# State-space summary kernel: GpSimd's own count returns the row buffers, the front work of a block is cut finer and placed sooner, and the PSUM banks are split three and four

## The edit

- A row buffer may be loaded again once GpSimd has done its products with it (`b_wb_pool`), not once VectorE has used these products (`b_used`).
- The front work is cut finer: the normalization of a block's input into four pieces, and exp, ln and the correction term into four pieces of 448 columns each, where one instruction did 1792. TensorE's sum of channel group g waits for the pieces of g alone.
- All places are new and mostly earlier: the SiLU of the convolution at step 2 in place of 8, `dt` at 9 to 16 in place of 13 to 15, the last product `w3` at 20 in place of 23, and the pieces of TensorE in another order, with the convolution between the in-projections.
- PSUM: the front work has three banks in place of four, in an order of reuse that a table (REPLACES) gives; the decays have four in place of three. In block 0, `dt3` borrows the fourth bank of the decays, and the decays of step 1 wait for its release.

```diff
@@ -162,14 +162,28 @@
 
 
 
-BEFORE_ACT = [("xhat", -6), ("u", -3), ("xi0", 0), ("xi1", 1), ("xi2", 3), ("xi3", 4), ("xc0", 8), ("xc1", 8),
-              ("xc2", 8), ("xc3", 8), ("dt0", 13), ("dt1", 14), ("dt2", 14), ("dt3", 15), ("exp", 16), ("ln", 17)]
-BEFORE_PE = [("xT", -8), ("xi0", -2), ("xi1", -2), ("xi2", -2), ("xi3", -2), ("conv0", 0), ("conv1", 1), ("conv2", 3),
-             ("conv3", 4), ("xp", 10), ("dt0", 12), ("dt1", 12), ("dt2", 12), ("dt3", 12), ("sum0", 18), ("sum1", 19),
-             ("sum2", 20), ("sum3", 21)]
-BEFORE_DVE = [("xp", 12), ("near", 13), ("relu0", 14), ("relu1", 15), ("relu2", 15), ("relu3", 16), ("lg", 18),
-              ("later0", 20), ("w0", 20), ("later1", 21), ("w1", 21), ("later2", 22), ("w2", 22), ("later3", 23),
-              ("w3", 23)]
+BEFORE_ACT = [("xhat0", -16), ("xhat1", -15), ("xhat2", -14), ("xhat3", -13), ("u", -9), ("xi0", -6), ("xi1", -5),
+              ("xi2", -3), ("xi3", -1), ("xc0", 2), ("xc1", 2), ("xc2", 2), ("xc3", 2), ("dt0", 9), ("exp0", 9),
+              ("dt1", 10), ("exp1", 10), ("ln0", 11), ("dt2", 11), ("exp2", 12), ("ln1", 12), ("ln2", 13), ("dt3", 16),
+              ("exp3", 16), ("ln3", 17)]
+BEFORE_PE = [("xT", -12), ("xi0", -9), ("xi1", -8), ("conv0", -6), ("xi2", -6), ("conv1", -5), ("xi3", -4),
+             ("conv2", -3), ("conv3", -1), ("xp", 4), ("dt0", 7), ("dt1", 7), ("dt2", 7), ("sum0", 13), ("sum1", 14),
+             ("sum2", 15), ("dt3", 15), ("sum3", 19)]
+BEFORE_DVE = [("xp", 6), ("relu0", 9), ("relu1", 10), ("lg0", 10), ("relu2", 11), ("lg1", 11), ("lg2", 13),
+              ("later0", 14), ("w0", 14), ("later1", 15), ("w1", 15), ("relu3", 16), ("later2", 17), ("w2", 17),
+              ("lg3", 18), ("later3", 20), ("w3", 20), ("near", -8)]
+
+
+
+FIRST_ACT = ["u", *(f"xi{g}" for g in range(DG)), *(f"xc{g}" for g in range(DG)), *(f"dt{g}" for g in range(DG)),
+             *(f"exp{g}" for g in range(DG)), *(f"ln{g}" for g in range(DG))]
+FIRST_PE = ["xT", "xi0", "xi1", "conv0", "xi2", "conv1", "xi3", "conv2", "conv3", "xp", *(f"dt{g}" for g in range(DG)),
+            *(f"sum{g}" for g in range(DG))]
+
+
+REPLACES = {"xT0": "dt1", "xT1": "dt2", "xi0": "dt3", "xi1": "xT0", "conv0": "xT1", "xi2": "xi0", "conv1": "xi1",
+            "xi3": "xi2", "conv2": "xi3", "conv3": "conv0", "xp": "conv1", "dt0": "conv2", "dt1": "conv3",
+            "dt2": "xp", "dt3": "dt0"}
...
-        front_bank = [unit[2], bank[0], bank[1], bank[2]]
-        pdecay = [y_ps[0], y_ps[1], unit[0]]
+        front_bank = [bank[0], bank[1], bank[2]]
+        pdecay = [y_ps[0], y_ps[1], unit[0], unit[2]]
...
             return [what for _, what in sorted(todo, key=lambda t: t[0])]
 
 
-        pe_order = [(name, k) for k in range(NBLK) for name in
-                    ["xT", *(f"xi{g}" for g in range(DG)), *(f"conv{g}" for g in range(DG)), "xp",
-                     *(f"dt{g}" for g in range(DG)), *(f"sum{g}" for g in range(DG))]]
+        pe_order = [(name, k) for k in range(NBLK) for name in (FIRST_PE if k == 0 else [name for name, _ in BEFORE_PE])]
...
                   **{f"conv{g}": f"xc{g}" for g in range(DG)}, **{f"dt{g}": f"w{g}" for g in range(DG)}}
-        uses = [(name, k, half) for name, k in pe_order if name[:3] not in ("sum", "bia") for half in range(1 + (name == "xT"))]
-        pbank = {use: front_bank[n % 4] for n, use in enumerate(uses)}
-        before_use = {use: uses[n - 4] for n, use in enumerate(uses) if n >= 4}
-
+        pbank, before_use = {**dict(zip((("xT0", 0), ("xT1", 0), ("xi0", 0)), front_bank)), ("dt3", 0): pdecay[NDEC - 1]}, {}
+        for k in range(NBLK):
+            for use, last_ in REPLACES.items():
+                if (use, k) not in pbank:
+                    early = ("dt0", 0) if (use, k) == ("xi0", 1) else (last_, k - (last_[:2] == "dt" and use != "dt3"))
+                    before_use[use, k] = early
+                    pbank[use, k] = pbank[early]
...
                         early_k, early_n = divmod(g - NBROW, len(SENT))
-                        sp.wait_ge(*steps_used(early_k * NSTEP + (SENT[early_n] + 1) * NPAIR))
+                        sp.wait_ge(b_wb_pool, pool_done(early_k * NSTEP + (SENT[early_n] + 1) * NPAIR - 1))
                     sp.dma_start(pbrow[g % NBROW][:, :], pbrow_d[k % 2, n, :][None, :].to_broadcast([P, BLK]))\
                         .then_inc(b_rows_in[g % NBROW], 16)
...
@@ -643,16 +659,13 @@
 
             a_ = nc.scalar
             p = k % 2
-            pexp = plater[p][:, :, 0:BLK]
-            if name == "xhat":
+            if name[:4] == "xhat":
+                j = int(name[4])
                 act.wait_ge(*marked("small", sum(k >= n for n in SMALL_OF) - 1))
                 act.wait_ge(*px_in("xhat", k))
-                rows_ = px[px_of["xhat", k][0]]
-                for j in range(NTILE):
-                    t = k * NTILE + j
-                    last = a_.activation(rows_[:, j, :], rows_[:, j, :], ACT.Identity, scale=psm[:, 5, t:t + 1],
-                                         bias=psm[:, 7, t:t + 1])
-                last.then_inc(b_act, 1)
+                rows_, t = px[px_of["xhat", k][0]], k * NTILE + j
+                a_.activation(rows_[:, j, :], rows_[:, j, :], ACT.Identity, scale=psm[:, 5, t:t + 1],
+                              bias=psm[:, 7, t:t + 1]).then_inc(b_act, 1)
             elif name == "row":
                 act.wait_ge(*marked("bias", 0))
                 a_.activation(pbias[:, :], pwide[0:1, :], ACT.Copy).then_inc(b_act, 1)
...
@@ -684,17 +697,19 @@
                 g = int(name[2])
                 act.wait_ge(*marked(name, k))
                 if k:
-                    act.wait_ge(*marked("sum3", k - 1))
+                    act.wait_ge(*marked(f"sum{g}", k - 1))
+                z = pbank[name, k][:, 0:BLK]
+                a_.activation(plog[:, g, :], z, ACT.Abs, bias=dtb[:, g:g + 1]).then_inc(b_act, 1)
+            elif name[:3] == "exp":
+                g = int(name[3])
+                act.wait_ge(*marked(f"dt_act{g}", k))
                 if k >= 2:
                     act.wait_ge(*steps_used((k - 1) * NSTEP))
-                z = pbank[name, k, 0][:, 0:BLK]
-                a_.activation(plog[:, g, :], z, ACT.Abs, bias=dtb[:, g:g + 1]).then_inc(b_act, 1)
-            elif name == "exp":
-                act.wait_ge(*marked("dt_act3", k))
-                a_.activation(pexp, plog[:, :, :], ACT.Exp, scale=-1.0).then_inc(b_act, 1)
+                a_.activation(plater[p][:, g, 0:BLK], plog[:, g, :], ACT.Exp, scale=-1.0).then_inc(b_act, 1)
             else:
-                act.wait_ge(*marked("exp", k))
-                a_.activation(plog[:, :, :], pexp, ACT.Ln, bias=1.0).then_inc(b_act, 1)
+                g = int(name[2])
+                act.wait_ge(*marked(f"exp{g}", k))
+                a_.activation(plog[:, g, :], plater[p][:, g, 0:BLK], ACT.Ln, bias=1.0).then_inc(b_act, 1)
 
         def act_decay(act, s):
 
@@ -703,6 +718,8 @@
                 act.wait_ge(*marked(f"later{2 * h + 1}", k))
             if s == 0:
                 act.wait_ge(lora_deq, 4 + NLIN)
+            if s == 1:
+                act.wait_ge(*marked("w3", k))
             for j in range(2):
                 g, q = 2 * h + j, 2 * s + j
...
-                pe.wait_ge(*marked("ln", k))
+                pe.wait_ge(*marked(f"lg{g}", k))
+                pe.wait_ge(*marked(f"ln{g}", k))
                 pe.wait_ge(*marked(f"relu{g}", k))
                 pexp = plater[k % 2][:, g, 0:BLK]
                 parts = [(ident, pdrive[k % 2][:, g, :]), (ident, plog[:, g, :]), (ident, pexp), (negident, pcor[:, g, :])]
                 for n, (one, part) in enumerate(parts):
-                    last = t.matmul(pbank[f"dt{g}", k, 0][:, 0:BLK], one[:, :], part, start=(n == 0), stop=(n == 3))
+                    last = t.matmul(pbank[f"dt{g}", k][:, 0:BLK], one[:, :], part, start=(n == 0), stop=(n == 3))
...
-            elif name == "lg":
-                dve.wait_ge(*marked("exp", k))
+            elif name[:2] == "lg":
+                g = int(name[2])
+                dve.wait_ge(*marked(f"exp{g}", k))
                 if k:
-                    dve.wait_ge(*marked("sum3", k - 1))
-                v.tensor_scalar(pcor[:, :, :], plater[p][:, :, 0:BLK], 1.0, -1.0, ALU.add, ALU.add).then_inc(b_dve, 1)
+                    dve.wait_ge(*marked(f"sum{g}", k - 1))
+                v.tensor_scalar(pcor[:, g, :], plater[p][:, g, 0:BLK], 1.0, -1.0, ALU.add, ALU.add).then_inc(b_dve, 1)
             elif name[:5] == "later":
                 g = int(name[5])
                 dve.wait_ge(*marked(f"sum{g}", k))
```

More of the change, by code:

```diff
@@ L478, in program @@
         pe_steps = [what for _, what in pe_placed]
-        READER = {"xT": "u", "xp": "xp_sb", **{f"xi{g}": f"xi_sb{g}" for g in range(DG)},
+        READER = {"xT0": "u", "xT1": "u", "xp": "xp_sb", **{f"xi{g}": f"xi_sb{g}" for g in range(DG)},
                   **{f"conv{g}": f"xc{g}" for g in range(DG)}, **{f"dt{g}": f"w{g}" for g in range(DG)}}
```

(48 more changed lines are left out.)

4 lines of the change are left out of this document (2 added, 2 removed).

## The program it belongs to

```python
xi, z = split(layer_norm(x) @ in_proj_w)
xc = silu(causal_depthwise_conv4(xi) + conv_b)
dt, Bm, Cm = split(xc @ x_proj_w)             # 16, 16, 16 columns
dt = softplus(dt @ dt_proj_w + dt_proj_b)
A = -exp(A_log)                               # (512, 16)
def step(h, inp):                             # over all 2048 tokens
    h = exp(dt_t[..., None] * A) * h + dt_t[..., None] * B_t[:, None, :] * x_t[..., None]
    y = sum(h * C_t[:, None, :], axis=-1)
```

## Where the time went without the edit

| | |
|---|---|
| time, median of 3 runs | 1045.18 us (1041.98 to 1064.27) |
| the profiled execution | 1044.42 us, span 1042.6 us on core 0 |
| spans of the 8 cores | 1023.4 to 1042.6 us |
| busy, share of the span | VectorE 709.1 us (68%), TensorE 694.2 us (67%), ScalarE 592.5 us (57%), GpSimd 591.5 us (57%) |
| GpSimd's products, 192 of 2116 ns | 400.5 us, idle before them 233.0 us, of it 197.3 us put down to the DMA of `pbrow` |
| VectorE's multiply and sum, 512 of 621 ns | 309.7 us, idle before them 193.3 us, most of it put down to ScalarE's decays |
| ScalarE's decays, 512 of 626 ns | 313.5 us |
| ScalarE's exp and ln of the softplus, over 1792 columns at once | 1.69 us each, in the block from 312 to 390 us |
| DMA of one row into `pbrow` | 3.1 us from issue to landing |

### One profiled run, no edit

The page is one execution under the profiler, slowest core; times in us unless marked ns, Lnnn a source line. Parts: engine busy times, 40 slices in busy tenths (PEclk is TensorE's granted clock), DMA queues, the critical chain, the costliest instruction groups (busy, mean ns, idle before and its releaser), DMA issues. The chain is left out here.

```text
span 1042.6 us, 8845 instructions; the slowest of 8 cores (1023.4 to 1042.6 us)
## 1 busy us (share of the span) xinstructions
PE 694.2 (67%) x1956; PEld 367.8 (35%) x1956; DVE 709.1 (68%) x1735; ACT 592.5 (57%) x1075; POOL 591.5 (57%) x399
## 2 busy tenths in 40 slices
PE   1957976793794794794793794544064678687874
PEld 0324332231332331331341341221043566565653
DVE  1988248637857848847847847967779998885121
ACT  1232366656676666666666666657664866464433
POOL 1374545745576576576575575584876675462120
PEclk9968586575796796796796796756577879798888
DMA  6962001201111111111111111111021111110000
GB/s 152 219 195 72 19 27 34 56 26 37 44 45 37 59 31 37 56 33 37 54 35 37 36 36 37 31 54 34 18 81 41 52 50 32 53 49 0 1 1 20
DMA packets 44006, 51.28 MB, mean 49 GB/s; under 512 B 10542, under 2 KB 38514, under 8 KB 43954
## 3 DMA queue, kind: packets, MB, share of 16 engines
q1 hardware_dynamic: 40210, 50.55, 17.1%
q10 hardware_dynamic: 3744, 0.18, 0.3%
HBM read 49.90 MB, written 0.82 MB: 49 GB/s over the span
## 5 line engine op out<-in xcount | busy, mean ns | idle before, releaser
L640 POOL TENSOR_TENSOR pwb<-pdrive,pbrow 128x896 f32<-128x896 f32 x192 | 400.5, 2116 | 233.0 <-DMA pbrow<-before_rows 197.3
L841 DVE SCALAR_TENSOR_TENSOR pwb<-y_ps,pwb 128x448 f32<-128x448 f32 x342 | 204.2, 621 | 132.5 <-ACT y_ps L710 121.9
L710 ACT ACTIVATE y_ps<-plater,aneg 128x448 f32<-128x448 f32 x342 | 207.1, 626 | 82.2 <-DVE pwb L841 82.2
L841 DVE SCALAR_TENSOR_TENSOR pwb<-unit,pwb 128x448 f32<-128x448 f32 x170 | 105.5, 621 | 60.8 <-ACT unit L710 54.6
L710 ACT ACTIVATE unit<-plater,aneg 128x448 f32<-128x448 f32 x170 | 106.4, 626 | 38.7 <-DVE pwb L841 38.7
L1401 POOL TENSOR_TENSOR drive<-wx,rows 128x1024 f32<-128x1024 f32 x32 | 75.8, 2368 | 37.1 <-DVE unit L1574 32.6
L1574 DVE TENSOR_TENSOR_SCAN unit<-unit,drive 128x512 f32<-128x512 f32 x64 | 76.3, 1220 | 13.0 <-ACT unit L1154 10.2
L747 PE MATMUL bank<-pxi,pconv 128*128 128x448 f32 x192 | 76.8, 553 | 0.0
L832 DVE TENSOR_TENSOR pwb<-pdrive,unit 128x896 f32<-128x896 f32 x64 | 69.2, 1081 | 0.0
L755 PE MATMUL bank<-pxp,w_dt 16*128 16x448 f32 x48 | 39.1, 966 | 41.3 <-DVE pxp L798 41.3
L740 PE MATMUL bank<-pu,w_in 128*128 128x452 f32 x96 | 63.3, 800 | 4.2 <-ACT pu L665 4.2
(11 more groups left out here) (307 smaller groups left out, 1378.0 us busy)
## 6 DMA issues: line engine op xcount, KB each, us to landing
pbrow<-before_rows SPq DMA_DIRECT2D x96, 224.0 KB, 3.1
rows<-rows_scratch SPq DMA_DIRECT2D x32, 256.0 KB, 3.4
px<-in_before_dram SPq DMA_DIRECT2D x15, 448.0 KB
w_f<-in_L_attn_ffn_w_dram SPq DMA_DIRECT2D x2, 1024.0 KB
w_l<-in_L_ffn_qweights_dram SPq DMA_DIRECT2D x1, 1536.0 KB, 8.4
lora_scale<-in_L_ffn_scales_dram SPq DMA_DIRECT2D x2, 768.0 KB, 10.9
w_in<-in_L_attn_in_proj_w_dram SPq DMA_DIRECT2D x2, 512.0 KB, 7.6
w_qkv<-attn_in_proj_weight_dram SPq DMA_DIRECT2D x1, 768.0 KB
```

The costliest lines, as they stand in the source:

```text
L640: nc.gpsimd.tensor_tensor(dst, w, row, ALU.mult).then_inc(b_wb_pool, 1)
L710: nc.scalar.activation(pdecay[q % NDEC][:, 0:BLK], plater[k % 2][:, g, 0:BLK], ACT.Exp, scale=aneg[:, g, n:n + 1]).then_inc(b_decay, 1)
L841: v.scalar_tensor_tensor(pwb[s % NWB][:, j, :], pdecay[(2 * s + j) % NDEC][:, 0:BLK], 1.0, pwb[s % NWB][:, j, :], ALU.mult, ALU.mult, accu ...
```

## On the chip

New time over old: 0.9745, so faster.

With the change the kernel takes 1016.63 us, the median of four runs (1015.69 to 1019.88), against 1044.78 us before: ratio 0.9745, 95% interval 0.9712 to 0.9778. It is faster by 2.5%, a third of the forecast 80 us, and outside the forecast range of 925 to 1012 us. The profiled execution took 1019.88 us, with spans of 1005.4 to 1018.1 us. Some executions of any of these kernels fall into a slower state of the chip: the medians here are taken over all runs, the ratios and their intervals over the others alone.

The account below looks back on a forecast made before the run. It took in-order coupling of the engines, not one engine, to bound the eight blocks. Seven blocks saving 11 us each, 77 us, and perhaps 3 in the last gave 1045 - 80 = 965 us, range 925 to 1012.

Parts of the forecast that it names:

- What bounds the blocks: In the eight blocks, in-order coupling, not one engine: VectorE waits 18.3 + 3.3 us for decays behind ScalarE awaiting TensorE's front work.
- One smaller reading: GpSimd's 28.5 us idle in a block: 19.8 us for rows held by VectorE's stalls, 8.7 for the next block's last product.
- the step that failed: Several steps between each TensorE piece and its reader remove about 9 of VectorE's 12.5 us idle outside the SiLU gap.
- its other side: Three front banks make chains, TensorE at clock 0.76 delivers late, about 3 us a block lost: 1066 us; slower: 0.05.
- Seven blocks carry front work, set-up stays: Seven blocks save 11 us each, 77 us; the last may give 3; set-up and the core's own tokens stay.
- The SiLU gap: VectorE's 9.1 us gap at the SiLU shrinks only in part, to 5 to 6 us, saving about 3.
- The finer pieces: Four exps of 448 columns cost 0.8 us more than one; with ln and correction about 2 us a block given back.

## Review

### Why the prediction was right in its direction and wrong in its size

**What the forecast was.** It said 965 us, from 1045: the block's period would fall from 78.8 to about 67 us, mostly because TensorE would have finished each piece of front work when ScalarE came for it; seven blocks would gain 11 us each, the last one 3, and set-up and the core's own tokens would stay. Measured were 1016.6 us.

**What bounds the blocks: right.** Neither before nor after does an engine fill the block; VectorE waits for decays while ScalarE stands ahead of front work. Giving the row buffers back sooner in the kernel of before, without the other parts, changed nothing (ratio 1.0026, 0.9973 to 1.0078), although 197 us of GpSimd's idle time had been put down to the row DMA. One smaller reading was wrong: 8.7 us of GpSimd's idle time in a block before were put down to the last product of the next block (`w3`), but GpSimd went on at 348.15 us, and that product only began at 348.85 us.

**The main cause of the small gain: the step that failed.** The prediction held that the new places give TensorE several steps between each piece and its reader, so that about 9 of the 12.5 us a block that VectorE idles outside its gap at the SiLU go. Only about 2 went. A block before (core 0) has 78.6 - 55.5 - 9.1 = 14.0 us of such idle time, a block after (core 4) 75.1 - 57.1 - 5.9 = 12.1. ScalarE waits for TensorE longer than before, 16.2 us a block in place of 12.8, since the waits of its four copies of the in-projections grew from 5.5 to 9.7 us. The block therefore fell only from 78.6 to 75.1 us: 3.2 us from the SiLU gap and 1.9 from the rest, less 1.6 for VectorE's added work.

What made these waits is where the in-projections start. They need `u`, the normalized and transposed block, and in the changed kernel ScalarE makes it three steps ahead of the first copy. The waits for the first two in-projections are 1.20 and 2.65 us, those for the other two 2.9 each: there the new order puts a convolution between two in-projections, so that a pair takes 5.7 us (501.43 to 507.1 us in the trace), while ScalarE comes for the next copy after two steps, with only some 2.4 us of decays in between. With `u` alone made three steps sooner the first two waits went, the block took 70 us and the kernel 991.6 us, 25 us less. The two waits behind a convolution stayed (5.4 us together), and no run changed that order. With four front banks in place of three the four waits stayed 9.7 us, so the banks are not their cause.

**The clock of TensorE, which the sum left out.** The prediction named a mean clock of 0.76 only on its other side, and priced every wait as if the places alone made it. The first two in-projections of a block ran at a granted clock of 0.50 (1.2 GHz), behind an idle stretch of 3.04 us, and took 4.3 us each in place of 2.6; the last sum, behind one of 6.65 us, took 5.1 us in place of 3.1. By the Trainium skill (TensorE: Matmul & The Clock Gate, Part 1: The HAM clock gate) the lower rate is the default state, and activity releases it; the trace agrees, with the clock at 0.50 behind these stretches and at 1.00 from 500.5 us on, in the midst of continuous work. With unread matmuls in the idle stretches the in-projection took 2.6 us and the last sum 3.1, and the kernel 1005.1 us, 11.5 us less although it did more. Making `u` sooner also shortened the idle stretches, so the 25 us of that run hold a part of the clock's; the two were not added.

**The row buffers, in the changed kernel.** Giving them back by VectorE again, in the changed kernel, cost 15 us (1031.9 us), although the same part alone is worth nothing in the kernel before. Its blocks of 78.5 us have 34.1 us at 1.2 GHz, those of 75 us have 27.3, VectorE waits for GpSimd in neither, and 19 of 40 blocks are long ones, against one of 40. That this is the way in which the row buffers matter is read from the traces and not shown; what sets off the longer stretch stays open.

**"Seven blocks carry front work, set-up stays": mis-sized.** A piece at a negative place of block 1 stands ahead of the very first step, where nothing can hide it, and block 6 has less to do. On a typical core the first step began 19.4 us later, block 6 was 9.6 us shorter, blocks 0 to 5 gained 3.0 + 16.7 = 19.7 us where the forecast had 6 x 11 = 66, and block 7 gained 3.3. This core fell short of the forecast gain by 66 us in all (13.9 in place of 80): 46 of them are the blocks 0 to 5, and 19 the head. Moving block 1's pieces into block 0 brought the first step to 105.5 us and block 0 to 95.6 us, for the same 1016.8 us: most of these pieces' time is needed wherever they stand, though that core was 8.8 us ahead at the end of block 0 before it lost a part again.

**The SiLU gap: right.** Forecast 5 to 6 us in place of 9.1, measured 5.9. **The finer pieces: the size fits.** Forecast 2 us a block given back; VectorE's busy time in a steady block went from 55.5 to 57.1 us and ScalarE's from 52.0 to 52.6. What they cost in time no run isolates, and nor does one isolate the fourth decay bank.

**What the sum did not know about the metric.** A typical core gained 14 us. The time is that of the slowest core, and in the trace before the change that core had two blocks of 87 us among its first, at a mean clock of 0.69 in place of 0.76, with the same work. The trace of the changed kernel has none of these; in these two traces that is worth about as much again, nothing in the forecast stood for it, and without it the forecast would have missed by more. What makes the long blocks was not found.

**Still missing to 965 us.** With `u` sooner 27 us remain: the block takes 70 us, not 67, and the first step still begins late (at 129.9 us on core 1, against 115.0 before). These were not taken apart.

### What to carry to other kernels

Before moving work sooner in an in-order schedule, add up what the feeding engine has to do between two places, at the clock it will really have there, and compare it with the time that its reader spends between the same places; more distance ahead of the first piece helped the first two here (3.9 us of waits gone), and left those that a neighbour stands too close to (5.4 us). Distance for one piece is not distance for the next. Look at what the feeding engine does just before the chain: behind an idle stretch an in-projection took 4.3 us here in place of 2.6. And count the first and the last turn of a software pipeline by themselves, for work placed ahead of a turn lies open in front of the first.

### What the runs showed of the hardware

- The same block took one of two lengths, in step with its time at the lower granted clock: 75 us with 27.3 us at 1.2 GHz, and 78.5 us with 34.1 us, in neighbouring blocks of one core (row buffers given back by VectorE). Before the change it was 78.6 us with 37.6, and 87.7 us with 53.7, on one core too.
- VectorE's `tensor_scalar` on 128x448 (SBUF to SBUF) took 0.39 us while GpSimd was idle or just about to start, but 1.42 and 1.53 us in the midst of a run of GpSimd's products (461.3 and 465.4 us, GpSimd at work from 454.2 to 466.7 us). Both long ones ended some 0.25 us after the GpSimd product that was running when they began (462.69 against 462.44 us, 466.95 against 466.69). By the Trainium skill (SBUF — State Buffer, 🔬 SBUF: two separate sides) an instruction of VectorE in a 2-port perf mode and one of GpSimd exclude each other, and the one that starts first holds the ports for its whole length. The four durations fit that; whether these instructions ran in such a mode the trace does not say, and no run here isolated it. Cut finer, this correction costs VectorE 1.42 + 1.53 + 0.39 + 0.39 = 3.7 us a block, where one instruction of 1792 columns took 1.53 us before (core 0, 331.92 us):

```profile
461.27 1.42 DVE L827 TENSOR_SCALAR pcor<-plater 128x448 f32<-128x448 f32 x1
...
465.42 1.53 DVE L827 TENSOR_SCALAR pcor<-plater 128x448 f32<-128x448 f32 x1
...
470.16 0.39 DVE L827 TENSOR_SCALAR pcor<-plater 128x448 f32<-128x448 f32 x1
...
482.43 0.39 DVE L827 TENSOR_SCALAR pcor<-plater 128x448 f32<-128x448 f32 x1
...
454.23 12.46 POOL L656 TENSOR_TENSOR pwb<-pdrive,pbrow 128x896 f32<-128x896 f32 x6 [7.82 <-DVE pwb L858]
```
